# The bias of groups 7 to 15: three-row TensorE products against an accumulating transfer onto the loaded tokens

## The diff under test

For groups 7 to 15 the bias product is left out. Instead GpSimd issues one accumulating transfer per group: it adds the bias row, read from DRAM for each of the 128 partitions and each of the 4 tiles, onto the group's `xg`, after ScalarE has normalised all four tiles of it. The issue stands in the step of the group before, ahead of the scatters. VectorE waits for the transfer ahead of the group's first residual sum. Groups 0 to 6 keep the products.

```diff
+    BIAS_BY_DMA = LEAD + 2
...
+        bias_added = sem("bias_added")
...
+            def add_bias(n, par):
+
+                pool.wait_ge(xn_ready, (n + 1) * G)
+                pool.dma_start(xg[:, par, :, :],
+                               gnn_b.partition_broadcast(P).unsqueeze(1).to_broadcast([P, G, D]),
+                               accum_op=ALU.add).then_inc(bias_added, 16)
+
             def step(n, par, kind):
                 if kind == "tiles":
                     low_parts(n - 1, 1 - par)
...
                         i, tile_par = early(n, par, 0)
                         add(i - 1, 1 - tile_par)
+                    if n + 1 < NG:
+                        add_bias(n + 1, 1 - par)
                     scatter(n - 1, 1 - par, range(G) if n + 1 < NG else [0, 1])
                     add(*early(n, par, 0))
...
+                if not is_first(n, BIAS_BY_DMA):
+
+                    dve.wait_ge(bias_added, 16 * (n - BIAS_BY_DMA + 1))
                 for t in tiles:
                     dve.wait_ge(gnn_ready, n * G + t + 1)
                     nc.vector.tensor_tensor(h1[:, par, t, :], bank[2 + t % 2][:, 0:D], x_of(n, par)[:, t, :], ALU.add
...
-                nc.tensor.matmul(o, ones[0:3, :], bias3[:, :], start=True, stop=False)
+                with_bias = is_first(n, BIAS_BY_DMA)
+                if with_bias:
+                    nc.tensor.matmul(o, ones[0:3, :], bias3[:, :], start=True, stop=False)
                 for c in range(KC):
                     mm = nc.tensor.matmul(o, zt[:, t % 2, c * P:(c + 1) * P], gw_sb[:, c, :],
-                                          start=False, stop=(c == KC - 1))
+                                          start=(c == 0 and not with_bias), stop=(c == KC - 1))
```

## What the kernel has to compute

```python
def _L0_gnn_ref(x, adj, weight, bias):
    deg = adj.sum(axis=1)
    deg_inv_sqrt = jnp.where(deg > 0, jax.lax.rsqrt(deg), 0.0)
    norm_adj = adj * deg_inv_sqrt[:, None] * deg_inv_sqrt[None, :]
    support = jnp.einsum('bni,io->bno', x, weight)
    output = jnp.einsum('nm,bmo->bno', norm_adj, support)
    return output + bias
...
x = x + _L0_gnn_ref(_layernorm(x, axis=-1), adj, L0_gnn_weight, L0_gnn_bias)
x = x + _L0_ffn_ref(_layernorm(x, axis=-1), L0_ffn_Wg, L0_ffn_bg, L0_ffn_W1, L0_ffn_W3, L0_ffn_W2)
```

## The kernel as it stood

| | before |
|---|---|
| time, median of 3 runs | 815.44 us (813.9 to 816.67) |
| the profiled execution: its own time | 815.97 us |
| the profiled execution: its span | 814.2 us |
| TensorE busy | 733.3 us (90%) |
| VectorE busy | 545.6 us (67%) |
| ScalarE busy | 421.9 us (52%) |
| GpSimd busy | 410.7 us (50%) |
| software DMA queue, share of 16 engines | 25.4% |
| hardware DMA queue, share of 16 engines | 26.3% |

### Profiler output for the unedited kernel

How to read it: one execution, slowest core, us unless ns; L and a number is a source line. 1 busy time by engine, 2 the same in 40 slices (tenths; PEclk the granted TensorE clock), 3 DMA queues, 4 the chain that set the end, 5 groups by cost and what they waited for, 6 DMA issues and landing times. The chain is left out here.

```text
span 814.2 us, 22754 instructions
## 1 busy us (share of the span) xinstructions
PE 733.3 (90%) x6608; PEld 634.0 (78%) x6609; DVE 545.6 (67%) x1932; ACT 421.9 (52%) x1007; POOL 410.7 (50%) x423
## 2 busy tenths in 40 slices
PE   4997554999999998999999999999999999999991
PEld 3776343788887877788788888888888888888881
DVE  4667797778777787778876666666666665656561
ACT  2766793566675766678434434344443434444330
POOL 2267342766686666666756434344343433334343
PEclk9998767899999999999999999999999999999996
DMA  8983242365554556454466664554545445453532
GB/s 261 372 317 113 73 132 72 110 130 126 146 138 95 132 120 137 93 108 94 88 127 126 118 89 64 73 69 66 78 59 72 65 66 72 59 79 57 74 48 31
DMA packets 149696, 88.56 MB, mean 109 GB/s; under 512 B 100209, under 2 KB 141298, under 8 KB 149618
## 3 DMA queue, kind: packets, MB, share of 16 engines
q1 hardware_dynamic: 122866, 51.08, 26.3%
q0 software_dynamic: 26752, 36.46, 25.4%
HBM read 21.89 MB, written 47.00 MB: 85 GB/s over the span
## 5 line engine op out<-in xcount | busy, mean ns | idle before, releaser
L1375 PE MATMUL bank<-xt,weights 128*128 128x256 f16 x3408 | 388.9, 274 | 9.9 <-DVE weights L961 9.9
L1375 PEld LDWEIGHTS bank<-xt,weights 128*128 x3408 | 333.4, 98 | 52.0 <-issue 10.8
L552 POOL DMA_INDIRECT out_dram<-y,target x142 | 222.7, 1569 | 272.8 <-DVE y L1105 234.0
L627 ACT ACTIVATE silu<-bank,silu_scale 128x256 f32<-128x256 f32 x284 | 134.0, 472 | 246.3 <-PE bank L1375 183.3
L1344 PE MATMUL bank<-weights,shared 128*128 x1704 | 197.9, 273 | 1.0 <-issue 0.5
L1082 DVE SCALAR_TENSOR_TENSOR shared<-bank,up_scale,silu 128x256 f32<-128x256 f32 x284 | 134.9, 483 | 88.6 <-ACT silu L627 85.7
L1344 PEld LDWEIGHTS bank<-weights,shared 128*128 128x128 f16 x1704 | 165.4, 98 | 23.7 <-issue 4.2
L533 POOL DMA_INDIRECT routed<-rows,slot_index x128 | 128.5, 1004 | 58.6 <-issue 58.0
L1068 DVE TENSOR_TENSOR shared<-shared 128x256 f16<-128x256 f32 x284 | 134.7, 475 | 12.9 <-ACT shared L617 2.7
L617 ACT CAST shared<-shared 128x256 f16<-128x256 f32 x284 | 113.0, 398 | 38.4 <-DVE shared L1082 38.0
L1245 PE MATMUL bank<-gw_sb,zt 128*128 128x256 f32 x256 | 81.0, 443 | 0.0
(11 more groups left out here) (149 smaller groups left out, 539.2 us busy)
## 6 DMA issues: line engine op xcount, KB each, us to landing
weights<-in_L_ffn_W_dram SPq DMA_DIRECT2D x24, 512.0 KB, 9.4
out_dram<-h SPq DMA_DIRECT2D x16, 512.0 KB, 3.4
xg<-in_x_dram SPq DMA_DIRECT2D x14, 512.0 KB, 5.3
out_dram<-y,target POOLq DMA_INDIRECT x142, 3.9
routed<-pad_rows SPq DMA_DIRECT2D x8, 264.0 KB
routed<-rows,slot_index POOLq DMA_INDIRECT x128
xt<-routed SPq DMA_TRANSPOSE x71
xr<-routed SPq DMA_DIRECT2D x71, 8.0 KB
```

The costliest lines, as they stand in the source:

```text
L552: pool.indirect_dma_start(out, bass.IndirectOffsetOnAxis(ap=target[:, par, c:c + 1], axis=0), y[:, par, c, :], None, compute_op=ALU.add).t ...
L627: nc.scalar.activation(silu[:, hc % 2, :], bank[hc][:, 0:TILE], ACT.Silu, scale=silu_scale[:, 0:1]).then_inc(silu_ready, 1)
L1375: mm = nc.tensor.matmul(bank[hc][:, side * TILE:(side + 1) * TILE], halves[:, bass.ds(w + ((2 * side + a) * PIECE + k * HID + hc * P), P)] ...
```

## Forecast, written ahead of the run

TensorE, nearly full in groups 7 to 15, was taken as the bound. Each of 9 groups loses 2.1 us or so and gains 0.6 to 0.8: about +1.5 x 9 = 13 us, or 829 us, 8 times in 10 between 813 and 846.

## On the chip

| | before | after |
|---|---|---|
| time, median | 815.22 us (813.9 to 816.67) | 864.2 us (861.26 to 869.03) |
| ratio | | 1.06 (95%: 1.0554 to 1.0647) |
| the profiled execution: its own time | 815.97 us | 865.99 us |
| its span | 814.2 us | 864.2 us |
| TensorE busy | 733.3 us | 734.7 us |

The account below looks back on a forecast made before the run.

Parts of the forecast that it names:

- Slower: Whole kernel: slower by over 0.3%, chance 0.77; within 0.3%, 0.08.
- The first step: Groups 7 to 15: transfer lands in 6 to 8 us, delaying residual and third product 1.8 us, 0.5 us regained.
- The second step: GpSimd, first scatter to low parts: waiting for the last normalisation plus one more issue makes it 2.1 us later per group.
- GpSimd's lateness adds little where TensorE is already late: Low parts ending later, TensorE turning rows behind them: adds little if TensorE is already late, some 0.5 us otherwise.
- The gain of 0.6 to 0.8 us per group: TensorE, groups 7 to 15: 36 bias products left out, 0.2 us each, at most 7 us in all.
- The way to the other side: Transfer lands within 5 us, wait hidden; products' 7 us less 2 us for GpSimd: 811 us. Faster by over 0.3%: 0.15.

## Review

### Why the time came out 49 us longer and not 14

The cause, as the runs settle it: the bias transfer can only be issued once the last tile of the group is normalised, and it lands 9.2 us later. The residual sum waits for it, and TensorE stands idle behind the residual for 48.8 us in the changed kernel. A second chain, on GpSimd, is late for the same reason and costs 41 us where the first one is taken away.

- The landing: VectorE waits for it before the residual, and TensorE stops at the group's third product, because only two banks take turns. With a plain transfer issued by ScalarE, so that GpSimd kept its old order, and the wait of VectorE kept, the kernel took 861.1 us, 45 us more than before. TensorE's idle time behind the residual was 43.1 us.
- GpSimd: with the transfer and GpSimd's wait kept and only VectorE's wait taken away, it took 855.9 us, 41 us more. Here TensorE waits 30.2 us for the low halves of the normalised rows (the low parts), which GpSimd makes at the end of a run of work without a gap.

Both together give 49 us, not 86, since a late residual also gives GpSimd the time to catch up: in the changed kernel TensorE waits only 0.4 us for the low parts. The 48.8 us of TensorE's idle time behind the residual in the trace after the change are therefore no measure of what would come back without that wait: 8 us would.

Not all of the loss is idle time. The changed kernel and the one with the products left out and nothing in their place run the same 6571 TensorE products. Of the 51 us between their profiled spans (864.2 and 812.7 us) 41 us are idle time of TensorE and 10.4 us are longer busy time (734.7 against 724.3 us), with the granted clock at 0.50 right behind a stop.

Point by point:

- Slower was forecast, and so it came out; 829 us and the range up to 846 us were far too low.
- The first step was that the transfer lands late, so the residual starts late, and the group's third product waits for it through its bank. That mechanism was right; the step that failed is the size of this wait, 1.8 us per group in the forecast and 5.4 us in the trace (48.8 / 9). The forecast had the transfer land 7 us after the last tile is normalised, too short by 3 us. It was issued 0.3 us after that (1.0 us in one group) and landed 9.2 us after its issue, so the residual started 10.0 us after the normalisation (median). The reason that I gave for a long landing, that an accumulating transfer also reads its destination, was wrong: the same transfer without accumulation landed in 9.3 us. The Trainium skill, on its page "DMA: Bandwidth & Descriptors", section "Latency and other measured facts", puts the first byte of a transfer issued by GpSimd at about 1 us and of one issued in hardware at about 0.6 us; the runs agree with a difference that small, 9.3 us from GpSimd and 9.0 us from ScalarE. What is left is the source: a single row of 1 KB read 512 times lands in 9 us, distinct rows of tokens in 5.3 us. The two also ran at different moments beside different traffic, so that the repeated row is the cause is likely and not shown.
- The second step, that GpSimd's work up to the low parts ends later, had its largest part missing. I counted the wait and the issue, 2.1 us. The notes, which had been done before the last tile was normalised, fell behind the wait as well, 2.1 us more: the scatters started 3.9 to 4.1 us later in seven groups, 4.6 us in one and 1.2 us in the first. I took a lateness of 2.1 us to be worth 0.5 us where TensorE is not already late; with VectorE's wait taken away, GpSimd's wait and the transfer cost 4.5 us per group (41 / 9). GpSimd's wait alone, with no transfer at all, cost 26.7 us, and the transfer alone, issued without that wait, 16.2 us.
- That GpSimd's lateness adds little where TensorE is already late was right: 4 us lie between the kernel with the landing wait alone (45 us more than before) and the changed kernel (49 us more), whose landing wait is also the longer one.
- The gain of 0.6 to 0.8 us per group, 5 to 7 us in all, is not there. With the products left out and nothing in their place the kernel took 815.14 us against 814.92 us. TensorE's busy time fell by 9.0 us and its idle time rose by 7.5 us, 3.5 us of it behind the residual and the low parts.
- No term stood for the clock. From 140 to 420 us the granted clock fell from 0.98 to 0.90 after the change, and to 0.89 to 0.91 in the runs of 842 to 861 us. In the run with two transfers, of 924 us, it fell to 0.85. Right behind a gap of 5.5 us the clock was 0.50, and 8 products with the weight ran for 3.75 us, where 4 of them took 1.13 us before. Over the whole kernel this is the 10.4 us of longer busy time named above, nearly as much as the 14 us forecast in all.
- The way to the other side, a landing within 5 us and 811 us, failed twice: the landing was 9.2 us, and even without any transfer there is no gain.

That the bias came onto GpSimd at all follows from the way chosen: by the same page of the Trainium skill, section "SWDGE vs HWDGE vs iDMA", only transfers issued from GpSimd can accumulate. Each issue took 1.39 us of GpSimd in the changed kernel.

### What to carry to other kernels

Before work moves from a busy engine to one that is busy half the time, look at the stretch that counts: GpSimd was busy 50% of the whole kernel but 69% of the stretch from 140 to 420 us, and in each group its scatters, adds and low parts were one unbroken run that ended where TensorE needed its result. An instruction with a wait, put into an in-order queue, also delays everything behind it, so write down what used to run before that event; here the wait alone cost 26.7 us. And when a trace shows one large wait, take it away in a run before believing it is the price: a second chain of nearly the same length may stand right behind it.

### What the runs showed of the chip that I had not expected

- A transfer of 512 KB whose source is one row of 1 KB, repeated, landed in 9.0 to 9.3 us, from GpSimd or ScalarE, with or without accumulation; the load of 512 KB of tokens landed in 5.0 to 6.0 us (medians of the runs). Two such transfers issued by ScalarE back to back landed after 10.2 and 16.1 us, so the second cost 5.9 us.
- An accumulating issue took GpSimd 1.39 us, a plain one of the same shape 0.84 us. In the run where the accumulating one went out without waiting for the normalised tiles, it took 1.98 us (median).
- In the changed kernel GpSimd stood waiting for the last normalisation in eight groups. The issue began 0.3 us after the end of that ScalarE instruction in seven of them and 1.0 us after it in one (244.65 to 245.63).
- After a stop of 5.5 us TensorE ran at a granted clock of 0.50 from 255.3 to 259.0 us; ahead of the stop it was 1.00.
